# Expert values turned by transfers and blended 64 rows by 128 columns in a three-layer mixture-of-experts attention kernel

### Which function is being tuned?

```python
gate_v = jnp.einsum('btc,hec->bthe', x, Ws)
w, sel = jax.lax.top_k(gate_v, 2)
mix_v = jnp.einsum('bthk,bthke->bthe', sigmoid(w), one_hot(sel, E))
proj_v = jnp.einsum('btc,edc->bted', x, Wv)
v = jnp.einsum('bthe,bted->bhtd', mix_v, proj_v)
scores = jnp.einsum('bhid,bhjd->bhij', q * scale, k)
attn = jnp.einsum('bhij,bhjd->bihd', softmax(scores), v)
```

### What was edited?

`pv` loses its zero slots. Sixteen transfers per element, one for each pair of token half and expert, place its rows in `pvT`, which now has 16 slots of 128 filled rows; VectorE's turn is dropped. `mix` is laid out as two halves without zeros, and its two operations per element become four. `mix_rows` has 128 columns per slot, 64 for each half; a blend is a product of 64 rows by 128 columns, one from each half of the rows, into two banks. There are two jobs of blends (`vmix0`, `vmix1`) with two banks each where there were four jobs with one. The keys are copied for the attention in the token order that `v` now has, four copies where there were two. The diff, cut to its core:

```diff
@@ -53,11 +53,11 @@
 BETWEEN = {0: ["v", "mT1", "blocks"], 1: ["xT", "aT"], 2: ["low", "gate", "pv0"], 3: [("qk", 0), "omix1"],
-           4: [("qk", 2)], 5: [("shift", 1), ("qk", 4)], 6: [("shift", 3), ("qk", 6)], 7: [("shift", 5), ("qk", 7), "vmix0"], 8: [("shift", 7)]}
+           4: [("qk", 2)], 5: [("shift", 1), ("qk", 4)], 6: [("shift", 3), ("qk", 6)], 7: [("shift", 5), ("qk", 7)], 8: [("shift", 7)]}
 AFTER = {2: [("top", 0), "omix0", "pv1", ("top", 1)], 3: [("top", 2), ("qk", 1)],
 ...
          5: [("shift", 2), "pvT", ("qk", 5)], 6: ["mT0", ("shift", 4)],
-         7: [("shift", 6), "vmix1", "stats"], 8: ["vmix2", "vmix3", "denT", "normalize", "weights"]}
+         7: [("shift", 6), "vmix0"], 8: ["vmix1", "stats", "denT", "weights", "normalize"]}
 STAGE_OF = {"denT": "attend", "weights": "attend", "blocks": "output", "aT": "output", "res": "output", "mT1": "attend", "hold": "attend", "v": "attend", "stats": "norm", "normalize": "norm"}
@@ -71,7 +71,9 @@
-    if what in ("mT0", "mT1", "xT", "gate", "pv0", "pv1", "res", "denT") or name == "qk" or name[1:4] == "mix":
+    if what in ("vmix0", "vmix1"):
+        FFN_BANKS[what] = [(f"{what}{r}", r) for r in range(2)]
+    elif what in ("mT0", "mT1", "xT", "gate", "pv0", "pv1", "res", "denT") or name == "qk" or name[0:4] == "omix":
@@ -247,10 +249,10 @@
-        mix = sb("mix", [P, H, NT, E, 2])
+        mix = sb("mix", [P, H, 2, NT, E])
 ...
-        pv = sb("pv", [P, NT, E, 2, DH])
-        pvT = sb("pvT", [P, NL, DH])
+        pv = sb("pv", [P, NT, E, DH])
+        pvT = sb("pvT", [P, 16, DH])
@@ -290,7 +292,7 @@
-        mix_rows = f_bdv[:, 0:NL * 4 * H].rearrange("p (l m h) -> p l m h", m=4, h=H)
+        mix_rows = f_bdv[:, 0:16 * 8 * H].rearrange("p (l m h) -> p l m h", m=8, h=H)
@@ -531,6 +534,13 @@
                                 sp.dma_start(maskP[32 * j:32 * j + 32, :, :], maskT[j::GH, :, :]).then_inc(maskP_in, 16)
+                        elif front is not None and what == "pvT":
+                            n = front + phase * B
+                            all_moved(sp, jobs, ("pv0", "pv1"), i)
+                            if n:
+                                sp.wait_ge(vmix_done, n)
+                            for n_e in range(NT * E):
+                                sp.dma_start(pvT[n_e::16, :, :], pv[:, n_e // E, n_e % E, :]).then_inc(pvT_in, 16)
                         elif (what == "mT0" and front is not None) or (what == "mT1" and attend is not None):
@@ -578,8 +586,15 @@
-                for r in (heads(0), heads(1)):
-                    step.link(pool.tensor_copy(own_half[r, :], own16[r, 0:4] if r.start == 0 else own16[r, 4:8]))
+                step.link(pool.memset(own_half[:, :], 1.0))
+                blocks = own_half[:, :].rearrange("p (x a n) -> p x a n", x=2, a=2)
+                for x_half in range(2):
+                    for r in (heads(0), heads(1)):
+                        own = blocks[r, x_half, :, :]
+                        step.link(pool.affine_select(out=own, in_=own, compare_op=ALU.is_ge, fill=0.0,
+                                                     base=-16 * x_half, pattern=[[-32, 2], [-8, 2]], channel_multiplier=1))
+                        step.link(pool.affine_select(out=own, in_=own, compare_op=ALU.is_ge, fill=0.0,
+                                                     base=16 * x_half + 7, pattern=[[32, 2], [8, 2]], channel_multiplier=-1))
@@ -648,19 +663,24 @@
                             pool.sem_inc(keys_free, 1)
-                            pool.tensor_copy(keyh[:, :], xTh[:, :])
-                            pool.tensor_copy(keyl[:, :], xTl[:, :]).then_inc(keys_held, 1)
+                            for t in range(NT):
+                                for key, source in ((keyh, xTh), (keyl, xTl)):
+                                    last = pool.tensor_copy(key[:, P * t:P * t + P].rearrange("p (x a r l) -> p x a r l", x=2, a=2, r=2),
+                                                            source[:, P * t:P * t + P].rearrange("p (r a x l) -> p x a r l", x=2, a=2, r=2))
+                            last.then_inc(keys_held, 1)
                         elif norm is not None and what == "stats":
 ...
                                 pool.wait_ge(mixT_ready, front + (phase * B + 1))
-                                for j in range(0, NL, 8):
-                                    pool.tensor_tensor(mix_rows[:, j:j + 8, :, :],
-                                                       mixT[:, :, j:j + 8].rearrange("p h l -> p l h").unsqueeze(2).to_broadcast([P, 8, 4, H]),
-                                                       own_half[:, :].unsqueeze(1).unsqueeze(3).to_broadcast([P, 8, 4, H]),
-                                                       ALU.mult).then_inc(bdv_ready, 1)
+                                for j in range(0, 16, 8):
+                                    for x_half in range(2):
+                                        at = 16 * x_half + j
+                                        pool.tensor_tensor(mix_rows[:, j:j + 8, 4 * x_half:4 * x_half + 4, :],
+                                                           mixT[:, :, at:at + 8].rearrange("p h l -> p l h").unsqueeze(2).to_broadcast([P, 8, 4, H]),
+                                                           own_half[:, 4 * x_half:4 * x_half + 4].unsqueeze(1).unsqueeze(3).to_broadcast([P, 8, 4, H]),
+                                                           ALU.mult).then_inc(bdv_ready, 1)
                         elif output is not None and what == "blocks":
@@ -884,14 +904,10 @@
                         for t in range(NT):
-                            last = dve.scalar_tensor_tensor(mix[:, :, t, :, 0], egate[:, t, :, :], 1.0, mask_of[n % 2][:, t, 0, :, :], ALU.add, ALU.mult)
+                            for x_half in range(2):
+                                last = dve.scalar_tensor_tensor(mix[:, :, x_half, t, :], egate[:, t, :, :], 1.0, mask_of[n % 2][:, t, 0, :, :], ALU.add, ALU.mult)
                         step.link(last)
-                        dve.transpose(mixT[:, :, :], mix[:, :, :, :, :].rearrange("p h n e x -> p h (n e x)")).then_inc(mixT_ready, 1)
-
-                    def values_turned():
-                        all_moved(dve, jobs, ("pv0", "pv1"), i)
-                        dve.transpose(pvT[:, :, :].rearrange("p l d -> p d l"),
-                                      pv[:, :, :, :, :].rearrange("p n e x d -> p d (n e x)")).then_inc(pvT_ready, 1)
+                        dve.transpose(mixT[:, :, :], mix[:, :, :, :, :].rearrange("p h x n e -> p h (x n e)")).then_inc(mixT_ready, 1)
@@ -1033,7 +1047,7 @@
-                        act.activation(pv[:, t, :, 0, :], read(f"pv{t}")[:, :].rearrange("p (e d) -> p e d", d=DH),
+                        act.activation(pv[:, t, :, :], read(f"pv{t}")[:, :].rearrange("p (e d) -> p e d", d=DH),
@@ -1055,8 +1069,10 @@
                             j = int(name[4])
-                            act.activation(vm[:, :, 8 * j:8 * j + 8], read(name)[:, :].rearrange("p (l d) -> p d l", d=DH),
-                                           ACT.Copy, scale=0.5).then_inc(freeing(name), 1)
+                            for r in range(2):
+                                at = 16 * r + 8 * j
+                                act.activation(vm[:, :, at:at + 8], read(f"{name}{r}")[:, :].rearrange("p (l d) -> p d l", d=DH),
+                                               ACT.Copy, scale=0.5).then_inc(freeing(f"{name}{r}"), 1)
                         elif what == "mT0":
@@ -1278,15 +1294,16 @@
                             if j == 0:
-                                pe.wait_ge(pvT_ready, front + (phase * B + 1))
-                            pe.wait_ge(bdv_ready, 4 * front + (4 * phase * B + j + 1))
-                            o = out_of(name)
-                            pe.sem_inc(tiles_begun, 1)
+                                pe.wait_ge(pvT_in, 16 * NT * E * (front + (phase * B + 1)))
+                            pe.wait_ge(bdv_ready, 4 * front + (4 * phase * B + 2 * j + 2))
+                            o = [out_of(f"{name}{r}") for r in range(2)]
                             for k in range(8):
-                                for r in (heads(0), heads(1)):
-                                    last = pe.matmul(o[r, DH * k:DH * k + DH], mix_rows[r, 8 * j + k, :, :].rearrange("p m h -> p (m h)"),
-                                                     pvT[r, 8 * j + k, :], start=True, stop=True)
-                            done(last, name)
+                                last = [pe.matmul(o[r][:, DH * k:DH * k + DH], mix_rows[heads(r), 8 * j + k, :, :].rearrange("p m h -> p (m h)"),
+                                                  pvT[heads(r), 8 * j + k, :], start=True, stop=True) for r in range(2)]
+                            for r in range(2):
+                                done(last[r], f"{name}{r}")
+                            if j == 1:
+                                pe.sem_inc(vmix_done, 1)
```

(15 more changed lines are left out.)

### Where does the old version spend its time?

The page is one execution under the profiler, slowest core; times in us unless marked ns, Lnnn a source line. Parts: engine busy times, 40 slices in busy tenths (PEclk is TensorE's granted clock), DMA queues, the critical chain, the costliest instruction groups (busy, mean ns, idle before and its releaser), DMA issues.

```text
span 1164.2 us, 31884 instructions
## 1 busy us (share of the span) xinstructions
PE 1026.5 (88%) x13722; PEld 817.0 (70%) x13722; DVE 792.9 (68%) x1463; ACT 542.2 (47%) x1104; POOL 268.1 (23%) x271
## 2 busy tenths in 40 slices
PE   4698999999999976799999988788999999999994
PEld 3577777777777754677777776566777777777774
DVE  4768878788787743556555556468788887888721
ACT  2255564655646542333322333144656556465552
POOL 7102322223212222111101111111224212242211
PEclk8699999999999995988888988789999999999996
DMA  4000000000000000000000000000000000000001
GB/s 105 1 2 7 2 7 2 6 6 2 7 2 6 7 4 3 2 3 3 3 2 3 3 3 2 2 2 1 7 5 4 7 2 6 3 5 7 2 7 41
DMA packets 16553, 8.49 MB, mean 7 GB/s; under 512 B 7072, under 2 KB 16416, under 8 KB 16416
## 3 DMA queue, kind: packets, MB, share of 16 engines
q1 hardware_dynamic: 15600, 6.06, 2.1%
q10 hardware_dynamic: 816, 0.39, 0.1%
HBM read 3.04 MB, written 1.05 MB: 4 GB/s over the span
## 4 chain that ended last, share of the span: by engine, by line
PE 60%; DVE 26%; issue 5%; ACT 5%; POOL 3%; DMA 0%; SPq 0%; POOLq 0%; DVEq 0%; ACTq 0%
PE bank L1398 9%; PE bank L1243 8%; DVE negm L905 7%; DVE pvT L893 6%; PE bank L1287 6%; PE bank L1220 4%; PE bank L1229 3%; DVE qkl L899 3%; PE bank L1248 3%; PE bank L1231 3%; PE bank L1230 3%; POOL vm L635 2%; ACT yT L1089 2%; PE bank L1211 2%; PE bank L1304 2%
## 5 line engine op out<-in xcount | busy, mean ns | idle before, releaser
L905 DVE TENSOR_REDUCE negm<-bank 128x2 f32<-128x512 f32 x256 | 164.9, 688 | 47.4 <-PE bank L1220 47.3
L1019 ACT ACTIVATE PT<-bank 128x512 f32<-128x512 f32 x256 | 151.7, 600 | 38.2 <-PE bank L1231 29.5
L660 POOL TENSOR_TENSOR bdv<-mixT,own_half 128x512 f32<-128x512 f32 x64 | 84.5, 1355 | 245.4 <-DVE mixT L889 245.4
L1032 ACT ACTIVATE qkh<-bank 128x512 fp32r<-128x512 f32 x128 | 76.8, 600 | 137.5 <-PE bank L1213 135.6
L667 POOL TENSOR_TENSOR bdo<-maskP,own 128x512 f32<-128x512 f32 x64 | 98.8, 1575 | 179.3 <-DMA maskP<-maskT 179.3
L1243 PE MATMUL bank<-PT,v 128*32 128x256 f32 x2048 | 127.5, 389 | 1.6 <-ACT PT L1019 1.6
L899 DVE TENSOR_TENSOR qkl<-bank,qkh 128x512 fp32r<-128x512 f32 x128 | 88.4, 690 | 52.8 <-ACT qkh L1032 52.4
L1025 ACT ACTIVATE attn<-bank 128x256 f32<-128x256 f32 x128 | 70.0, 656 | 95.3 <-PE bank L1243 95.3
L1229 PE MATMUL bank<-qkh,keyh 128*128 128x512 f32 x256 | 111.7, 436 | 1.1 <-issue 0.6
L1243 PEld LDWEIGHTS bank<-PT,v 128*32 128x32 f32 x2048 | 89.9, 167 | 31.0 <-issue 15.2
L1220 PE MATMUL bank<-xTh,qkh 128*128 128x256 f32 x512 | 96.3, 305 | 14.3 <-DVE negm L905 13.8
(11 more groups left out here) (215 smaller groups left out, 1920.6 us busy)
## 6 DMA issues: line engine op xcount, KB each, us to landing
qkh<-nmT SPq DMA_DIRECT2D x128, 2.0 KB, 1.7
maskP<-maskT SPq DMA_DIRECT2D x64, 32.0 KB, 1.8
x<-L_attn_hidden_states SPq DMA_DIRECT2D x1, 896.0 KB, 9.1
out<-x SPq DMA_DIRECT2D x1, 896.0 KB, 4.8
bdv<-L_ffn_Wq SPq DMA_DIRECT2D x1, 512.0 KB, 5.4
bdv<-L_ffn_Wk SPq DMA_DIRECT2D x1, 512.0 KB, 7.0
bdv<-L_ffn_Wv ACTq DMA_DIRECT2D x1, 256.0 KB, 5.4
bdv<-L_ffn_Wo SPq DMA_DIRECT2D x1, 256.0 KB, 7.5
```

What stands on the lines that cost most here:

```text
L905: dve.tensor_reduce(negm[:, :, h], bank[b][:, :].rearrange("p (n j) -> p n j", n=NT), X, ALU.max, negate=True).then_inc(free[b], 1)
L1019: act.activation(PT[:, slot:slot + 2, t, :], read(f"ST{c}{t}")[:, :].rearrange("p (a i) -> p a i", a=2), ACT.Exp, scale=DH ** -0.5).then_i ...
```

### What were the times without the change?

| what | value |
|---|---|
| median of three runs | 1162.32 us |
| profiled execution, its own time / its span | 1166.23 / 1164.2 us |
| TensorE busy (share of span) | 1026.5 us (88%) |
| weight loads busy | 817.0 us (70%) |
| VectorE busy | 792.9 us (68%) |
| ScalarE busy | 542.2 us (47%) |
| GpSimd busy | 268.1 us (23%) |
| chain that ended last | PE 60%, DVE 26%, ACT 5%, issue 5% |
| the pvT turn of VectorE, sixteen times | 72.0 us, 4501 ns each |
| matmul of the blends, 2048 instructions | 70.7 us busy |
| ScalarE's reading of one bank of blends (vm) | 598 ns |
| VectorE's mix operation (L887) | 291 ns |
| mean granted clock of TensorE, share of full speed | 0.931 |

### What happened to the run time?

Change in run time: +2.1%.

The changed kernel takes 1192.15 us (median of 4 runs) against 1164.1 us before (4 runs beside them): ratio 1.0209, 95% interval 1.0158 to 1.026. It is slower; forecast were 1103 us, and a range that ended at 1140. The ratio compares fast runs alone; one of the four runs of the changed kernel, at 1212.24 us, was a slow one.

What follows compares the result with a forecast made beforehand. VectorE was taken to bound part of each 48.7 us element, with TensorE leading once the pvT turn went. 3.0 + 1.2 - 0.5 = 3.7 us per element, 16 elements, 59 us: about 1103 us, range 1072 to 1140.

Steps and rivals of the forecast that it cites:

- Its two savings: Per element in the attention stages: 3.0 us back from VectorE's dropped pvT turn and 1.2 us saved on the blends.
- VectorE's relief: VectorE-led stretch from the maxima to the pvT turn: without the turn TensorE leads, about 3 us per element back.
- The blends: TensorE's blends, about 4.2 us per element: half as many with doubled weight columns, 1.2 us taken as saved.
- the two cases that the prediction gave: Blend cost per element: about 3.4 us if weight loads lead, half of 4.2 us if moving columns do.
- The strongest rival of the prediction: 64-row blends not running beside each other: 6.8 us instead of 4.2, about 1180 us; slower overall was given 0.07.
- The wait at the transposes of the sums: After the last blend both banks end together, so the next transposes wait for a 0.6 us eviction: 0.5 us lost.
- the sixteen transfers: Transfers replacing the pvT turn: about 10 us to issue after eviction near 172 us, off the path, blends starting near 199.

### Why was the prediction wrong?

**The main cause.** The blends now fill two banks at a time, and both are banks that other work needs right before and right behind. In the changed kernel TensorE waits 0.7 us per turn until the last projection is read out of one of them (11.3 us in all) and 1.17 us until ScalarE has read both for the transposes of the sums (16.4 us in all), and in nine of twelve turns the granted clock falls to half for 3.4 us, at 1.5 us a time. With the same change and only the banks chosen so that neither wait arises, the kernel took 1143.79 us instead of 1192.15 us (0.9844 of the kernel before, 0.9778 to 0.991, against 1.0209), and no turn showed a fall of the clock. A turn lasted 47.5 us; in the changed kernel it was 49.4 us, or 50.9 with a fall. The turns account for 37 us of the difference; some 14 us of it lie between the attention layers and are not shown to come from the banks. With the sums' transposes alone in another bank the kernel took 1166.14 us, with the first blends alone in other banks 1176.61 us.

Together these losses come to 3 us a turn on average; the prediction's sum had 0.5 us of them. Yet the two waits do not explain the whole miss: without them a turn became 1.1 us shorter than before the change (47.5 instead of 48.6), where the sum had 4.2 us of savings. Its two savings were too large as well.

**VectorE's relief, forecast at 3.0 us per element.** The largest term of the sum, and the step that failed: from a stretch of 15 us on VectorE with 12 us of TensorE work in it, 3 us were taken to be TensorE's loss, all of it to come back. The kernel before, with all but one of the 64 columns left out of VectorE's turn of the expert values from the second element on, took 1143.65 us, and an element's turn became 47.1 us instead of 48.6: 1.5 us. The waits of TensorE had said so: it waited for the maxima behind that operation 1.5 us a turn (7.3 us in five). In the whole stretch, from 180.58 to 195.28 us, it stood idle for 2.1 us, of which 0.7 us lay ahead of the operation and so could not come back with it. The rest of the 4.5 us operation ran beside work that TensorE had queued. In the changed kernel VectorE's update of `x` comes behind two added mixing operations, and TensorE's wait for it grew by 0.4 us a turn, so 1.1 us net were left of the 3.0. The chain names the engine that was last at each moment; what came back here when that engine became quicker was what the other had stood idle, 1.5 us of 4.5.

**The blends, forecast to save 1.2 us.** They cost 3.94 us at full clock (2.00 and 1.94) instead of about 4.2 us: 0.2 us saved. There are half as many instructions, at 62 ns each instead of 33 (64 in 3.94 us, 128 in 4.17). Of the two cases that the prediction gave, loads of 128 weight columns leading (3.4 us) or moving columns leading (half of 4.2), the first is the nearer, and still too cheap. The Trainium skill (TensorE: Matmul & The Clock Gate, Step-by-step: what each phase is for) says that the time of a load scales with its columns; the trace agrees in the direction, with 135 ns for 64 columns and 188 ns for 128, 1.4 times for twice the columns.

**The strongest rival of the prediction,** blends that do not run beside each other at 6.8 us per element and 1180 us in all, came near the time by another way, and that was luck: 3.94 us lies well below 6.8, so its mechanism did not happen.

**The wait at the transposes of the sums, forecast at 0.5 us,** was 1.17 us. Two banks end at once and one engine reads both, 2 x 0.6 us, and the transposes write the one that is read second; the prediction had counted one reading. With the transposes in another bank an undisturbed turn became 1.2 us shorter (48.2 instead of 49.4).

**The wait ahead of the first blends was not foreseen at all;** the sum has nothing for it. Before, the first quarter of the blends took the bank that the last projection did not use. A job that needs both banks of the pair also meets the one that its neighbour has just filled. With the first blends in two other banks an undisturbed turn became 0.7 us shorter (48.7 instead of 49.4). The Trainium skill (TensorEngine Tiling (Array Packing), Gotcha 1: PSUM Pressure) warns that row tiles write to different banks and so raise the pressure on PSUM; the two waits of this kernel, 27.7 us, agree with it.

**The clock was not foreseen.** Before, all twelve turns show 1.00; after, nine show 0.97. The mean over the span hides the loss (0.931 and 0.928), since some other stretches had more of it in the changed kernel's profile: 0.88 instead of 0.66 from 20 to 60 us, and 0.90 instead of 0.83 after the last full turn. The stretch between the attention layers has 0.85 in both. The Trainium skill (TensorE: Matmul & The Clock Gate, What's actually happening) says that the clock depends on how busy TensorE has been; the runs agree, in that the falls went from nine of twelve turns to none when both waits were taken away, while the products stayed the same. With one of the two waits left, the clock fell in three turns (the one ahead of the first blends) or in four (the one at the transposes). Which idle time sets off a given fall stays open: with the blends moved ahead of the last scores and the sums in another bank, TensorE still waited 1.2 us for maxima at a new place in each turn, and the clock fell behind that wait in only one of twelve.

**What was right:** the sixteen transfers stay off the path. About 10 us were forecast for issuing them; it took 11.32 us and ended 16 us ahead of their reader, and the kernel that took 1143.79 us has them all.

The sum for an undisturbed turn: 48.6 us before, less 1.5 us of wait for the maxima, plus 0.4 us of longer wait for VectorE's `x`, less 0.2 us of blends, make 47.3 us; the kernel with both bank waits taken away shows 47.5. With 0.7 us ahead of the first blends and 1.2 us behind the last ones it comes to 49.4 us, as measured in the changed kernel, and with a fall of the clock to 50.9.

### What carries over to other kernels?

Before trading a product in one bank for two in a pair, list for each bank of the pair who holds it just before and who wants it just after, and price both waits with the readings of the engine that empties them, one after the other. Take the worth of a faster engine from the time that the engine waiting for it stands idle, not from its own length on the chain. Keep work that hides another engine's latency where it is: with the blends put earlier the bank's wait vanished, and a longer one came up at the place they had covered (1.2 us instead of 0.7; 1197.68 us in all).

### What did the runs show of the hardware?

- Two pauses of TensorE per turn, of 0.7 and 1.17 us, went with falls of the granted clock from 1.00 to 0.50 for 3.4 us in nine turns of twelve. With one of the two left the clock fell in three or four turns, with both taken away by the choice of banks in none, though pauses of up to 0.8 us at other places stayed. Before the change a pause of 1.5 us in one place per turn went with no fall at all, so the length of one pause alone does not tell.
- Blends of 64 rows by 128 columns into two banks come every 62 ns per instruction (64 in 3.94 us), although each weight load is shown with 188 ns.
- Sixteen transfers of 32 KB in rows of 256 bytes, 0.65 to 0.71 us of SyncE each (10.35 and 11.32 us for sixteen), cost the engines nothing that these runs show.
